# Attention step of a decoder kernel: part of a projection and the values' transpositions stand elsewhere in TensorE's program

## The chip, the cores and the metric

The kernel runs on one core of one Trainium2 chip. The metric is the device time of one execution in microseconds (us), as the median of several runs of the same program. The engines are TensorE (PE; its weight loads are shown as PEld), VectorE (DVE), ScalarE (ACT), GpSimd (POOL) and SyncE (SP, which issues the transfers). Each has its own instruction stream, and the streams meet in semaphores.

## The reference, cut to what matters

A decoder block on four batches of 512 x 512, with a layer normalisation after each of its three parts. Only the first part is touched by the change:

```python
q = rope((x @ Wq.T).reshape(B, L, 32, 64))      # 32 heads of queries
k = rope((x @ Wk.T).reshape(B, L, 8, 64))       # 8 heads of keys and values,
v = (x @ Wv.T).reshape(B, L, 8, 64)             # each used by 4 heads of queries
attn = einsum('bkgqd,bkld->bkgql', q, k) * SCALE
p = softmax(where(causal, attn, -inf))
out = einsum('bkgql,bkld->bkgqd', p, v)
x = layernorm(x + out @ Wo.T)
# then: quantised gated product with a side input (8-bit values), layernorm,
#       feed-forward with signed weights, layernorm
```

## The kernel before

The attention is cut into 16 steps. A step takes one head of keys and values (g modulo 8) and does two batches, b = 0 and b = 1; steps 0 to 7 do batches 0 and 1, steps 8 to 15 batches 2 and 3. In each batch four heads of queries follow, h = 0 to 3. So there are 128 heads, and (g, b, h) names one. Steps 1 to 5 are a loop in the program, the others are written out. From step 8 on the second part of the block (quantised products of the batches that are done) is laid between the attention's instructions by a table of slots; VectorE has most of it. After the attention comes the feed-forward part.

What TensorE does for head n is written out in order in `body` (L1922 to L1979). It begins with the transpositions of the probabilities' first two parts (4 tiles of 128 x 128 each, L1936 and L1937), and then computes two of the four row blocks of the next head's scores (L1939, L1940). A product for the output projection follows in most heads (`project_out`, L1942 and L1944), but not in heads (1, 0) and (1, 1) of a step, nor in step 0 before there is anything to project. Next are the third part of the probabilities (2 tiles, L1947), which needs the PSUM half of the first part free, and the other two row blocks of scores. Then comes the work that is named by h: at h = 0 the odd rows of the next queries' projection ("odd", 12 matmuls, L1953) and the reciprocals' transposition (`recips`), at h = 1 the transposition of the next values ("vT", 4 small matmuls, L1957) and, in b = 1, one output product, at h = 2 and h = 3 the keys' and values' projection and the even rows. Last is the product of probabilities and values (`values`, L1979).

Three waits of these instructions matter. The transpositions of a head wait until all its exponentials are done (`exped`, L1870), and those of the third part also for VectorE's subtraction on the first part (`p_lo`, L1869). A projection into the bank `m0` waits until the bank was read (`m0_read`, L1836).

Around it, for each head, ScalarE copies the output of the head before (L1272), copies the transposed probabilities' high part (L1265) and takes the exponentials of the next head (L1257). At (b, 1) it also copies the next queries' high parts (L1245) between the exponentials of row block 1 and those of row block 2, and then the values (L1251, L1252). VectorE takes the low parts (L1538), the row maxima (L1476), the sum of the output halves (L1484), and at h = 0, when `recips` is done, the normalisation (L1490), and with the odd rows the rotation (L1459, L1460). GpSimd has at (b, 0) and (b, 1) a fixed row of work: the key's low part (L1048, after ScalarE's L1240), the output's low part (L1087), the two rotations (L1053, L1054), and the queries' low parts (L1059).

```python
                        if h == 1 and nxt:
                            high_q(u + 1, (0, 1))
                        ...
                        if more:
                            exp(n + 1, (h + 1) % 2, 2)
                            exp(n + 1, (h + 1) % 2, 3)
```

## Time and profile before

| What | before |
|---|---|
| median of 3 runs | 1414.03 us (1411.48 to 1414.09) |
| the profiled execution, its own time | 1410.46 us |
| its span, first to last instruction | 1408.6 us |
| mean granted TensorE clock | 0.981 |
| busy PE / DVE / ACT / POOL | 92% / 72% / 64% / 56% of the span |
| transfers' share of 16 engines' time, both directions | about 25% |

The page gives busy shares as an average over the whole span. Between 100 and 500 us (steps 1 to 7) one step takes 63.5 us and repeats to about a tenth; between about 555 and 1100 us the steps carry the additional work and differ. A row of the timeline is one instruction, or several alike in a row; a matmul is pipelined, so that the next one can start before the modelled end of the one before. An idle time in square brackets is what the engine stood still just ahead of the row, and who released it.

### The profile page before, as it was taken

The page shows a single profiled execution, that of the slowest core. Times are in us where ns is not written, and L with a number is a line of the kernel's source. Part 1 is how long each engine was busy: PE and PEld are TensorE (multiplying, and loading weights), DVE is VectorE, ACT ScalarE, POOL GpSimd, SP SyncE. Part 2 cuts the span into 40 slices and gives each one's busy share as a digit, 9 for nine tenths or more (in the row PEclk, how much of TensorE's full clock was granted, in tenths as well). Part 3 has the DMA queues.
Part 4 walks back from the last instruction along what each step waited for, and adds up shares of the span by engine and source line. Part 5 has one row for each costly group of instructions (what it writes and reads, how often), then busy time and mean ns, then how long its engine had stood idle before and what let it go on. Part 6 is the DMA issues. An engine that isn't in the chain of part 4 may idle for free.

```text
span 1408.6 us, 25177 instructions
## 1 busy us (share of the span) xinstructions
PE 1293.1 (92%) x7101; PEld 1075.5 (76%) x7112; DVE 1012.7 (72%) x2491; ACT 904.2 (64%) x2140; POOL 783.6 (56%) x686
## 2 busy tenths in 40 slices
PE   3699999999999999989999999899998898999996
PEld 2578888887888877878887788788776675878784
DVE  3476777777777776888987888778896788965322
ACT  2477667677767776766775766677767764565332
POOL 3555565556555576545764557476661263746453
PEclk9899999999999999999999999999999998999998
DMA  4422222222222223233222222322223602100000
GB/s 176 151 68 71 76 52 60 52 65 54 69 62 71 71 59 90 83 90 83 61 69 61 68 61 53 91 54 68 54 60 121 239 16 75 45 16 30 1 30 30
DMA packets 54853, 98.78 MB, mean 70 GB/s; under 512 B 11744, under 2 KB 13792, under 8 KB 53728
## 3 DMA queue, kind: packets, MB, share of 16 engines
q1 hardware_dynamic: 54752, 97.57, 24.8%
q8 instruction: 47, 0.77, 0.2%
q14 instruction: 54, 0.44, 0.1%
HBM read 51.39 MB, written 4.19 MB: 39 GB/s over the span
## 4 chain that ended last, share of the span: by engine, by line
PE 75%; DVE 9%; ACT 6%; issue 5%; POOL 3%; DMA 1%; ACTq 0%; DVEq 0%; SPq 0%; POOLq 0%
PE m L1828 30%; PE ps_s L1828 9%; PE ps_o L1885 8%; PE m L2105 7%; PE ps_t L1873 7%; PE ps_s L2119 4%; PE ps_t L2119 3%; DVE pT_lo L1538 2%; PE m L1895 2%; ACT pT_hi L1265 2%; ACT probs L1257 1%; DVE o_sum L1490 1%; PE pc L1984 1%; DVE probs L1476 1%; POOL o_lo L1087 1%
## 5 line engine op out<-in xcount | busy, mean ns | idle before, releaser
L1257 ACT ACTIVATE probs<-probs,neg_max 128x128 f32<-128x128 f32 (+3 forms) x512 | 285.3, 559 | 151.8 <-DVE neg_max L1476 151.2
L1538 DVE TENSOR_TENSOR pT_lo<-ps_t,pT_hi 128x512 fp32r<-128x512 f32 (+1 forms) x384 | 220.7, 595 | 143.4 <-ACT pT_hi L1265 141.2
L1476 DVE CUSTOM_DVE_ANT_0 probs<-ps_s,mask 128x128 f32<-128x128 f32 (+3 forms) x512 | 228.2, 482 | 6.6 <-PE ps_s L1828 6.6
L1828 PE MATMUL ps_s<-k_st,q_st 128*128 128x256 f32 (+2 forms) x1024 | 232.3, 349 | 0.4 <-DVE neg_max L1476 0.4
L1873 PE MATMUL ps_t<-ident,probs 128*128 128x128 f32 x1280 | 185.5, 276 | 49.1 <-DVE pT_lo L1538 34.8
L1873 PEld LDWEIGHTS ps_t<-ident,probs 128*128 128x128 f32 x1280 | 146.8, 141 | 74.5 <-DVE pT_lo L1538 44.6
L1265 ACT ACTIVATE pT_hi<-ps_t 128x512 fp32r<-128x512 f32 (+1 forms) x384 | 186.1, 519 | 11.9 <-PE ps_t L1873 8.9
L1087 POOL TENSOR_TENSOR o_lo<-o_sum,o_hi 128x512 fp32r<-128x512 f32 x64 | 81.8, 1279 | 195.0 <-ACT o_hi L1279 194.9
L1885 PE MATMUL ps_o<-pT_hi,v_st 128*128 128x256 f32 (+2 forms) x512 | 168.7, 340 | 0.2 <-DVE o_sum L1484 0.2
L1136 POOL TENSOR_TENSOR hid_lo<-hid,hid_hi 128x512 fp32r<-128x512 f32 x64 | 83.0, 1297 | 133.7 <-ACT hid_hi L1441 133.6
L1885 PE MATMUL ps_o<-pT_lo,v_st 128*128 128x256 f32 (+2 forms) x512 | 155.4, 325 | 0.0
L1828 PEld LDWEIGHTS ps_s<-k_st,q_st 128*128 128x128 f32 x1024 | 152.8, 192 | 3.1 <-DVE neg_max L1476 0.6
L1272 ACT ACTIVATE o_part<-ps_o 64x512 f32<-64x512 f32 x128 | 75.9, 593 | 91.8 <-PE ps_o L1885 89.0
L1828 PE MATMUL m<-xT_hi,wqT_hi 128*128 128x512 f32 x256 | 102.6, 401 | 18.3 <-DVE xT_lo L1504 16.7
L1439 ACT ACTIVATE hid<-m,up_col 128x512 f32<-128x512 f32 x64 | 44.0, 688 | 110.9 <-PE m L2105 110.9
L1828 PE MATMUL m<-woT_hi,o_hi 128*128 128x512 f32 x256 | 105.3, 411 | 7.0 <-POOL o_lo L1087 5.2
L1885 PEld LDWEIGHTS ps_o<-pT_hi,v_st 128*128 128x128 f32 x512 | 97.3, 190 | 9.7 <-DVE pT_lo L1538 0.5
L1885 PEld LDWEIGHTS ps_o<-pT_lo,v_st 128*128 128x128 f32 x512 | 97.5, 190 | 7.7
L1828 PE MATMUL m<-xT_lo,wqT_hi 128*128 128x512 f32 x256 | 102.8, 402 | 0.0
L1828 PE MATMUL m<-xT_hi,wqT_lo 128*128 128x512 f32 x256 | 102.2, 399 | 0.0
L1828 PE MATMUL m<-woT_hi,o_lo 128*128 128x512 f32 x256 | 101.6, 397 | 0.0
L1828 PE MATMUL m<-woT_lo,o_hi 128*128 128x512 f32 x256 | 101.6, 397 | 0.0
(249 smaller groups left out, 3064.9 us busy)
## 6 DMA issues: line engine op xcount, KB each, us to landing
q_st<-q_tmp SPq DMA_DIRECT2D x512, 64.0 KB, 2.0
raw<-in_wq_t SPq DMA_DIRECT2D x32, 256.0 KB, 3.0
k_st<-k_st SPq DMA_DIRECT2D x64, 128.0 KB, 2.4
raw<-in_wo_t SPq DMA_DIRECT2D x32, 256.0 KB, 2.9
raw_b<-in_ffn_t SPq DMA_DIRECT2D x10, 512.0 KB, 6.8
y<-in_x_t SPq DMA_DIRECT2D x4, 1024.0 KB, 10.5
raw<-in_wkv_t SPq DMA_DIRECT2D x16, 256.0 KB, 3.8
y<-in_x SPq DMA_DIRECT2D x4, 1024.0 KB, 5.9
```

The source lines that it names most:

```text
L1087: pool.tensor_tensor(o_lo[:, buf, p, :], o_sum[:, :], f32(o_hi[:, buf, p, :]), ALU.subtract).then_inc(o_los, 1)
L1136: pool.tensor_tensor(hid_lo[:, n % 2, :], hid[:, n % 2, :], f32(hid_hi[:, n % 2, :]), ALU.subtract).then_inc(hid_los, 1)
L1257: act.activation(probs[:, h % 2, SO[i]:SO[i] + SW[i]], probs[:, h % 2, SO[i]:SO[i] + SW[i]], ACT.Exp, bias=neg_max[:, h % 2, i:i + 1], sca ...
L1265: act.activation(pT_hi[:, PT_FIRST[k]:PT_FIRST[k] + w, :], ps_t[:, (h + k) % 2, 0:P * w].rearrange("p (w c) -> p w c", c=P), ACT.Copy).the ...
L1272: act.activation(o_part[a:a + HD, :], ps_o[c:c + HD, :], ACT.Copy).then_inc(o_copied, 1)
L1476: dve.tensor_tensor_reduce(out=probs[:, h % 2, SO[i]:SO[i] + SW[i]], in0=ps_s[:, i % 2, 0:SW[i]], in1=mask[:, L - SW[i]:L], scale=-SCALE, ...
L1538: dve.tensor_tensor(pT_lo[:, d, :], ps_t[:, (h + k) % 2, 0:P * w].rearrange("p (w c) -> p w c", c=P), f32(pT_hi[:, d, :]), ALU.subtract).t ...
L1828: i = pe.matmul(dst, a, c, start=(j == 0), stop=(j == len(terms) - 1))
L1873: i = pe.transpose(ps_t[:, (h + k) % 2, P * c:P * (c + 1)], probs[:, h % 2, at:at + P], ident[:, :])
L1885: i = pe.matmul(ps_o[:, q0:L], v_st[:, buf, kt, v0:v0 + P], pT[:, blocks, :], start=(j == 0 and s == 0), stop=(j == 3 and s == 1))
L2105: i = pe.matmul(m0[:, :], w[:, P * k:P * (k + 1)], x2[:, b % 2, k, :], start=(k == 0 and x2 is xT_hi), stop=(k == KT - 1 and x2 is xT_lo))
L2119: i = pe.matmul(down_bank(t), hd[:, m % 2, P * t:P * (t + 1)], w[:, D:2 * D], start=(h == 0 and hd is hid_hi), stop=(h == HT - 1 and hd is ...
```

## The change

In the second batch of a step two pieces move ahead of the third part of the probabilities: in head (1, 0) the first 4 of the 12 matmuls of "odd", and in head (1, 1) the whole of "vT". `project` takes the part of its matmuls that it is to issue; only a part that begins at 0 waits for `m0_read`, and only one that ends the product signals `m0_full`. In batch b = 0, and for the other projections, the order is as it was. Nothing is added or removed, and the operands are the same.

```diff
-            def project(fill, b_next, what):
-                pe.wait_ge(m0_read, fill - 1)
+            def project(fill, b_next, what, part=slice(0, 3 * KT)):
+
+                if part.start == 0:
+                    pe.wait_ge(m0_read, fill - 1)
...
-                product(m0[:, :], terms).then_inc(m0_full, 1)
+                for j in range(part.start, part.stop):
+                    i = pe.matmul(m0[:, :], *terms[j], start=(j == 0), stop=(j == len(terms) - 1))
+                if part.stop == len(terms):
+                    i.then_inc(m0_full, 1)
...
+                        if (b, h) == (1, 0) and nxt:
+                            project(m0_fill(g, b, "odd"), 0, "odd", slice(0, KT))
+                        if (b, h) == (1, 1) and nxt:
+                            project(m0_fill(g, b, "vT"), 0, "vT")
                         if half == 1:
                             later("pe2", slot(g, b, h))
                         transpose_probs(n, h, 2)
...
                         if h == 0:
                             if nxt:
-                                project(m0_fill(g, b, "odd"), (b + 1) % HALF, "odd")
+                                project(m0_fill(g, b, "odd"), (b + 1) % HALF, "odd", slice(KT if b == 1 else 0, 3 * KT))
                             if prev:
                                 recips(*before(g, b), 1)
-                        if h == 1 and nxt:
-                            project(m0_fill(g, b, "vT"), (b + 1) % HALF, "vT")
+                        if (b, h) == (0, 1):
+                            project(m0_fill(g, b, "vT"), 1, "vT")
```

TensorE's program at head (0, 1, 0), that is in the second batch of step 0; `ps_t` with `probs` are transpositions of probabilities, `ps_s` scores, `m` the projection bank. Before:

```order
L1873 MATMUL ps_t<-ident,probs 128x128 x8
L1828 MATMUL ps_s<-k_st,q_st 128x256 x4
L1873 MATMUL ps_t<-ident,probs 128x128 x2
L1828 MATMUL ps_s<-k_st,q_st 128x384 x2
L1828 MATMUL ps_s<-k_st,q_st 128x512 x2
L1828 MATMUL m<-xT_hi,wqT_hi 128x512
L1828 MATMUL m<-xT_lo,wqT_hi 128x512
L1828 MATMUL m<-xT_hi,wqT_lo 128x512
```

The same place now, where L1856 is the line of the projection's matmuls and L1878 that of the transpositions:

```order
L1878 MATMUL ps_t<-ident,probs 128x128 x8
L1828 MATMUL ps_s<-k_st,q_st 128x256 x4
L1856 MATMUL m<-xT_hi,wqT_hi 128x512
L1856 MATMUL m<-xT_lo,wqT_hi 128x512
L1856 MATMUL m<-xT_hi,wqT_lo 128x512
L1856 MATMUL m<-xT_hi,wqT_hi 128x512
L1878 MATMUL ps_t<-ident,probs 128x128 x2
L1828 MATMUL ps_s<-k_st,q_st 128x384 x2
L1828 MATMUL ps_s<-k_st,q_st 128x512 x2
L1856 MATMUL m<-xT_lo,wqT_hi 128x512
L1856 MATMUL m<-xT_hi,wqT_lo 128x512
```

Four matmuls of 128 x 512 went ahead of the two transpositions, and the other eight stay where all twelve stood.

TensorE's program at the next head, (0, 1, 1), before; `k_tmp` holds the values that are transposed:

```order
L1873 MATMUL ps_t<-ident,probs 128x128 x8
L1828 MATMUL ps_s<-k_st,q_st 128x256 x4
L1873 MATMUL ps_t<-ident,probs 128x128 x2
L1828 MATMUL ps_s<-k_st,q_st 128x384 x2
L1828 MATMUL ps_s<-k_st,q_st 128x512 x2
L1841 MATMUL m<-ident,k_tmp 128x64 x4
L1828 MATMUL m<-woT_hi,o_hi 128x512
```

And now:

```order
L1878 MATMUL ps_t<-ident,probs 128x128 x8
L1828 MATMUL ps_s<-k_st,q_st 128x256 x4
L1843 MATMUL m<-ident,k_tmp 128x64 x4
L1878 MATMUL ps_t<-ident,probs 128x128 x2
L1828 MATMUL ps_s<-k_st,q_st 128x384 x2
L1828 MATMUL ps_s<-k_st,q_st 128x512 x2
L1828 MATMUL m<-woT_hi,o_hi 128x512
```

The four small transpositions moved from behind the scores to the place ahead of the third part. The other engines' programs are in the order of before.

## Rows read from the trace of the kernel before

**Rows 1.** The page's chain that ended last, by engine.

```profile
PE 75%; DVE 9%; ACT 6%; issue 5%; POOL 3%; DMA 1%; ACTq 0%; DVEq 0%; SPq 0%; POOLq 0%
```

**Rows 2.** Waits of PE: total us, times, longest.

```profile
PE ps_t L1873 <- DVE pT_lo L1538: 34.8, 38, 3.7
```

**Rows 3.** Timeline, PE, heads (4, 1, 0) to (4, 1, 2): start, us, engine, line.

```profile
340.06 0.72 PE L1828 MATMUL ps_s<-k_st,q_st 128*128 128x256 f32 x4
341.54 0.44 PE L1873 MATMUL ps_t<-ident,probs 128*128 128x128 f32 x2 [0.76 <-DVE pT_lo L1538]
341.74 1.09 PE L1828 MATMUL ps_s<-k_st,q_st 128*128 128x384 f32 x4
342.67 0.40 PE L1828 MATMUL m<-xT_hi,wqT_hi 128*128 128x512 f32 x1
...
345.48 0.60 PE L1895 MATMUL m<-ident,r_rep 128*128 128x128 f32 x4
...
349.49 0.44 PE L1873 MATMUL ps_t<-ident,probs 128*128 128x128 f32 x2 [0.76 <-DVE pT_lo L1538]
...
350.70 0.46 PE L1841 MATMUL m<-ident,k_tmp 64*128 64x64 f32 x4
351.09 0.50 PE L1828 MATMUL m<-woT_hi,o_hi 128*128 128x512 f32 x1
...
353.85 1.04 PE L1873 MATMUL ps_t<-ident,probs 128*128 128x128 f32 x8
```

**Rows 4.** Timeline, POOL, the same stretch.

```profile
346.41 1.29 POOL L1048 TENSOR_TENSOR k_st<-k_tmp,k_st 64x512 fp32r<-64x512 f32 x1 [2.02 <-ACT k_st L1240]
...
350.13 1.28 POOL L1054 TENSOR_TENSOR q_tmp<-q_tmp 128x512 f32<-128x512 f32 x1
```

**Rows 5.** Timeline, ACT, the same stretch.

```profile
353.25 0.18 ACT L1257 ACTIVATION_READ_ACCUMULATOR probs<-probs,neg_max 128x1 f32 x1
```

**Rows 6.** Timeline of ACT and of PE at head (4, 0, 2).

```profile
321.44 0.19 ACT L1257 ACTIVATION_READ_ACCUMULATOR probs<-probs,neg_max 128x1 f32 x1
...
321.68 1.09 PE L1873 MATMUL ps_t<-ident,probs 128*128 128x128 f32 x8 [0.39 <-ACT probs L1257]
```

**Rows 7.** Timeline of ACT and of PE at head (7, 1, 2).

```profile
546.49 0.19 ACT L1257 ACTIVATION_READ_ACCUMULATOR probs<-probs,neg_max 128x1 f32 x1
...
546.82 1.06 PE L1873 MATMUL ps_t<-ident,probs 128*128 128x128 f32 x8 [1.28 <-ACT probs L1257]
```

**Rows 8.** Timeline, POOL and DVE, heads (8, 1, 0) and (8, 1, 1).

```profile
603.05 1.29 POOL L1048 TENSOR_TENSOR k_st<-k_tmp,k_st 64x512 fp32r<-64x512 f32 x1 [2.02 <-ACT k_st L1240]
...
606.77 1.25 POOL L1054 TENSOR_TENSOR q_tmp<-q_tmp 128x512 f32<-128x512 f32 x1
...
602.75 0.69 DVE L1490 TENSOR_TENSOR o_sum<-o_sum,m 128x512 f32<-128x512 f32 x1 [0.62 <-PE m L1895]
...
604.78 3.52 DVE L1618 TENSOR_SCALAR y<-y,mv_n,norm_n 128x512 f32<-128x512 f32 x1
```

**Rows 9.** Timeline, PE, heads (8, 1, 1) and (8, 1, 2).

```profile
608.96 0.69 PE L1873 MATMUL ps_t<-ident,probs 128*128 128x128 f32 x2 [3.59 <-DVE pT_lo L1538]
...
616.21 1.04 PE L1873 MATMUL ps_t<-ident,probs 128*128 128x128 f32 x8
```

**Rows 10.** Windows: busy us of PE, PEld, DVE, ACT, POOL; PEclk, DMA share, GB/s.

```profile
609.00:616.00 7.00, 7.00 (x23) 5.46 (x24) 4.34 (x14) 4.26 (x13) 2.82 (x3) 0.53 0.26 58
```

**Rows 11.** Timeline, DVE, at heads (10, 1, 0) and (12, 1, 0).

```profile
741.15 3.52 DVE L1618 TENSOR_SCALAR y<-y,mv_n,norm_n 128x512 f32<-128x512 f32 x1 [0.15 <-DVE q_tmp L1460]
...
881.06 3.26 DVE L1591 TENSOR_TENSOR sm_b<-sm_b,bounds 128x4 f32<-128x4 f32 x1
```

**Rows 12.** Timeline, POOL and DVE, head (10, 0, 0) and (10, 0, 1).

```profile
706.27 1.28 POOL L1087 TENSOR_TENSOR o_lo<-o_sum,o_hi 128x512 fp32r<-128x512 f32 x1 [0.26 <-ACT o_hi L1279]
707.51 1.76 POOL L1053 TENSOR_TENSOR q_tmp<-q_tmp 128x512 f32<-128x512 f32 x1
...
706.88 1.23 DVE L1670 TENSOR_SCALAR xq<-xs 128x1024 bf16<-128x1024 f32 x1
```

## The prediction

> **What bounds the kernel now.** I read the chain of waits first. The reader is to see there that TensorE (PE) holds 75% of the span and VectorE and ScalarE together 15% [rows 1]: what shortens PE's stream counts, as long as it isn't held up by something else. The list of waits comes next. PE's largest wait is for the subtraction `pT_lo`, 34.8 us in 38 waits [rows 2]; it is the wait ahead of the third part of the probabilities, which the change fills. Then I read the timeline of one step of the loop, step 4, engine by engine. PE stands still for 0.76 us at 341.54 in head (1, 0) and for 0.76 us at 349.49 in head (1, 1), in the two places where no output product lies between the scores and the third part [rows 3]. The places are there in all 15 steps that have a next step. In steps 8, 10 and 12 the second one is far longer, 3.59 us in step 8 [rows 9].
>
> **Head (1, 0).** The last scores ahead of the gap start at 340.06 and take 0.72 us. The next instruction can follow some 0.16 us before their modelled end, as at 341.74 + 1.09 against 342.67, so at 340.62 [rows 3]. The twelve matmuls of "odd" take 345.48 - 342.67 = 2.81 us, 0.234 us each, four take 0.94 us. The third part starts at 341.56 instead of 341.54, which is nothing, and the reciprocals' transposition comes 0.92 us earlier, at 344.56. The new, earlier wait for `m0_read` costs nothing: VectorE read the bank in head (0, 3), ahead of the very `pT_lo` for which PE waits here anyway.
>
> **Head (1, 1).** "vT" stands from 350.70 to 351.09, and with the changes from and to another tile shape it costs 0.5 us [rows 3]. In the gap it costs nothing. Its wait is for VectorE's rotation, which again is ahead of this head's `pT_lo`. By PE's stream alone a step would be 0.92 + 0.50 = 1.42 us shorter.
>
> **What is late next.** That is the transposition at head (1, 2), which starts at 353.85 and needs all exponentials of its head. Their last instruction on ScalarE ends at 353.25 + 0.18 = 353.43 [rows 5]. At head (0, 2) PE did wait for this: the exponentials ended at 321.63 and PE began at 321.68, 0.05 us later, with 0.05 us more in the eight transpositions (1.09 against 1.04) [rows 3, 6]. So only 353.85 - 353.48 - 0.05 = 0.32 us of the 1.42 can be had, unless the exponentials come earlier too. They don't. Exponentials 2 and 3 are queued on ScalarE behind the two copies of L1245. The second of them needs GpSimd's L1054, which ends at 350.13 + 1.28 = 351.41, and the exponentials end 2.02 us later [rows 4, 5]: one copy and two exponentials, with no room between. L1054 is the fourth in a row without a hole that begins with L1048 at 346.41, after 2.02 us of waiting for ScalarE's L1240 [rows 4]. That copy is in head (1, 0), behind the exponentials of scores which the change doesn't move. So the chain from there to 353.43 stays, and the two PE gaps reappear in part at (1, 1) and (1, 2).
>
> **Ordinary steps.** The five loop steps give 0.32 us each, 1.6. The written-out steps 0, 6, 9, 13 and 14 I take to be alike except for the wait's end: in step 7 the exponentials ended at 546.68 and PE began at 546.82, 0.14 later [rows 7]. So they give 0.23 each, 1.15. Step 7 already waits 1.28 us there [rows 7] and gives 0. Step 11 I put at 0.3 without a row of its own, between 0 and 1.4. Together 3.05 us. Bounds: 0, if the freed time is all waited for, and 15 x 1.42 = 21 us, if nothing is late next; the value is near the low end since the exponentials' row decides it.
>
> **Steps 8, 10 and 12.** VectorE has an instruction of the second part of the block behind its rotation. In step 8 it starts at 604.78 and takes 3.52 us; the like is seen at 741.15 (3.52 us) and at 881.06, where four elements per partition take 3.26 us [rows 8, 11]. The first one ends 0.28 us after GpSimd's L1054 (608.02): it waited for GpSimd's row of additions to end. PE then starts the third part at 608.96 and (1, 2) at 616.21, 7.25 us apart where step 4 has 4.36 [rows 3, 9]. The clock's column says why: 0.53 of full speed from 609 to 616, that is, nearly all of it at the lower level of 1.2 GHz, after PE had stood still for 3.59 us [rows 9, 10].
>
> The change moves this instruction. The normalisation waited 0.62 us for PE's reciprocals until 602.75 [rows 8]. They come 0.9 us earlier, so it starts about 0.7 earlier, when VectorE is free, and the long instruction asks at about 604.08. GpSimd is then in L1048 (603.05 to 604.34), no longer in the next one. Which of the two engines gets its turn when an instruction of GpSimd ends? In the three steps GpSimd went on. At 706.88 VectorE asked during an L1087, was done at 708.11, and it was GpSimd's next addition, begun at 707.51, that took 1.76 us instead of about 1.25 [rows 8, 12]: there VectorE came first. What differs is that in the three losing cases the request fell into an instruction that itself followed another without a hole. The new request falls into L1048, which began after a wait [rows 8], as the L1087 of the winning case did [rows 12]. So I take it that VectorE gets its turn at 604.34.
>
> The Trainium skill (SBUF - State Buffer, Who interferes with whom) says that VectorE in a two-port mode, or with two SBUF inputs, and a reading GpSimd shut each other out, the later one blocked until the first instruction is over. By it VectorE would go on at the end of the one addition that it met; in step 8 it went on only at the end of the last, L1054 [rows 8]. For the changed kernel the rule gives the end of L1048, the forecast of this part.
>
> The price in step 8: the subtraction `pT_lo` is then no longer behind the long instruction, the third part starts near 605.6, and the gap at (1, 1) is about 1 us. The gap of 1.28 us in step 7 left the clock up: the eight transpositions behind it took 1.06 us, as at full speed [rows 7]. (1, 2) is bound by the exponentials: GpSimd's row ends at 608.02 + 0.2 for the turn given away; from there step 4 needs 353.43 - 351.41 = 2.02 us to the exponentials' end, plus 0.14: 610.4. Against 616.21 that is 5.8 us. Step 10 has the same pattern and more of VectorE's other work behind: 5.4 us. In step 12 the first of three short instructions gets its turn, but the second, 0.1 us behind, meets GpSimd's next one, which has no hole ahead. By the three losing rows it waits as before; what is left is "vT", 0.5 us. If it wins, it is 5.6 us. I take 0.5, the row of the same pair of instructions.
>
> **Sum.** 3.05 + 5.8 + 5.4 + 0.5 = 14.75 us. Against the profiled execution's own 1410.46 us that gives 1395.7. This execution was 3.6 us below the median of the runs, 1414.03; from the median the time is **1399.3 us**, the number I give. Its own range is 1396 to 1403.
>
> **Rivals.**
> - VectorE doesn't get its turn in steps 8 and 10. Then the third part stays at 608.96, the clock falls as before, and each of the three steps gives 0.5. Sum 3.05 + 1.5 = 4.6, time 1409.5. For it: three losses in just this row of additions [rows 8, 11]; and the request comes only 0.26 us before the end of L1048. Against: the winning row is the same pair L1087, L1053 [rows 12]. 20%.
> - It gets its turn in step 12 too: 19.85 us, 1394.2. 12%.
> - PE's stream is all that counts: 21 us or more, 1393 or below. Against it stand 0.42 us of slack at (1, 2) [rows 3, 5]. 3%.
> - The freed time is waited for elsewhere, and nothing in steps 8 to 12 moves: between 1412 and 1416, say 1413. It would need `pT_lo` of head (1, 1) or the output's low part to be bound by the same GpSimd row; I find 0.4 us and more of room. 9%.
> - Slower: the clock. The ordinary steps now have two waits close together, about 0.9 us at (1, 1) and 0.7 at (1, 2), where they had 0.76 at (1, 0) and (1, 1). If that makes the clock fall, a stretch of some 6.4 us at half speed as in step 8 loses 3.2 us. It decides from the second such step on (6.4 against 4.6 won); with three it is 1414 + 9.6 - 4.6 = 1419. Against it: step 7's 1.28 us left the clock up [rows 7]. 6%.
>
> **Chances.** The forecast has 50%, the rivals 20, 12, 3, 9 and 6. A change of about 0.2%, 2.8 us, is what the measurement can tell. Faster by more: 50 + 12 + 3 and 15 of the 20, so 80%; the same: 9 and the other 5, 14%; slower: 6%. The range is 1391 to 1411: it takes in the case without the turn and the one with all three.
>
> **What would show it.** In the changed profile: (1) in the loop steps the wait ahead of the third part in head (1, 0) is gone, and the projection's first four matmuls are there; (2) in head (1, 1) some 0.9 us of idle time remain in spite of "vT"; (3) (1, 2) begins with a wait of about 0.7 us for ScalarE's exponentials, and a loop step is 0.3 us shorter; (4) L1054 ends as long after L1048's start as before; (5) the instruction of 3.52 us is gone in steps 8 and 10, an addition of GpSimd there takes about 0.2 to 0.5 us longer, and the clock stays up. The forecast is wrong if the waits at (1, 2) are absent (then more is won), if 3.5 us instructions still stand in steps 8 and 10, or if the clock's column falls in an ordinary step.

## The result

The changed kernel takes **1406.45 us** (median of 6 executions, 1405.28 to 1407.80); the kernel before, on the same chip, 1412.00 (6, 1410.12 to 1414.09). The ratio is 0.9960, 95% interval 0.9947 to 0.9972. It is 5.55 us faster; the forecast was 14.75 us and 1399.3, within a range of 1391 to 1411.

| What | before | after |
|---|---|---|
| the profiled execution, its own time | 1410.46 us | 1407.77 us |
| its span | 1408.6 us | 1406.0 us |
| mean granted TensorE clock | 0.981 | 0.979 |

The page's chain that ended last, by engine, of after; [rows 1] is its counterpart:

```profile
PE 68%; DVE 11%; issue 8%; ACT 7%; POOL 4%; DMA 1%; DVEq 0%; ACTq 0%; SPq 0%; POOLq 0%
```

PE has lost 7 points; VectorE, ScalarE and GpSimd together have 4 of them, "issue" has 3. The list of PE's waits of after (total us, times, longest) names what it waits for:

```profile
PE ps_t L1878 <- DVE pT_lo L1538: 25.6, 23, 4.2
...
PE ps_t L1878 <- ACT probs L1257: 21.5, 29, 4.2
```

The wait for `pT_lo` fell from 34.8 us in 38 waits [rows 2] to 25.6 in 23: fifteen waits are gone, one per step, but the longest grew. The wait for the exponentials was 14.3 us in 19 before.

**An ordinary step.** Timeline of after, PE, heads (4, 1, 0) to (4, 1, 2):

```profile
340.37 0.40 PE L1856 MATMUL m<-xT_hi,wqT_hi 128*128 128x512 f32 x1
340.60 0.42 PE L1878 MATMUL ps_t<-ident,probs 128*128 128x128 f32 x2
...
346.75 0.46 PE L1843 MATMUL m<-ident,k_tmp 64*128 64x64 f32 x4
347.93 0.44 PE L1878 MATMUL ps_t<-ident,probs 128*128 128x128 f32 x2 [0.71 <-DVE pT_lo L1538]
...
352.49 1.09 PE L1878 MATMUL ps_t<-ident,probs 128*128 128x128 f32 x8 [0.63 <-ACT probs L1257]
```

The first gap of [rows 3] is filled, the second stays at 0.71 us in spite of "vT", and a wait of 0.63 us for the exponentials has come up at (1, 2), where there was none. From (0, 1, 0) to (7, 1, 0), seven steps, the transpositions that open a head come 2.55 us earlier than before, 0.36 us a step.

**Step 8.** Timeline of after, POOL, then DVE, heads (8, 1, 0) and (8, 1, 1):

```profile
600.99 1.28 POOL L1048 TENSOR_TENSOR k_st<-k_tmp,k_st 64x512 fp32r<-64x512 f32 x1 [2.02 <-ACT k_st L1240]
602.23 1.26 POOL L1087 TENSOR_TENSOR o_lo<-o_sum,o_hi 128x512 fp32r<-128x512 f32 x1
603.45 1.26 POOL L1053 TENSOR_TENSOR q_tmp<-q_tmp 128x512 f32<-128x512 f32 x1
604.67 1.26 POOL L1054 TENSOR_TENSOR q_tmp<-q_tmp 128x512 f32<-128x512 f32 x1
```

```profile
601.17 0.68 DVE L1460 TENSOR_TENSOR q_tmp<-m,cos_sb 128x512 f32<-128x512 f32 x1
602.00 4.21 DVE L1618 TENSOR_SCALAR y<-y,mv_n,norm_n 128x512 f32<-128x512 f32 x1
606.14 0.68 DVE L1538 TENSOR_TENSOR pT_lo<-ps_t,pT_hi 128x512 fp32r<-128x512 f32 x1
```

VectorE now asks at 602.00, while L1048 runs (600.99 to 602.27), as foretold. It isn't served at 602.27 but at the end of the whole row, 605.93, and needs 4.21 us where it needed 3.52 [rows 8]. PE's timeline of after shows what follows, in steps 8, 10 and 12:

```profile
606.87 0.69 PE L1878 MATMUL ps_t<-ident,probs 128*128 128x128 f32 x2 [4.11 <-DVE pT_lo L1538]
...
613.22 1.03 PE L1878 MATMUL ps_t<-ident,probs 128*128 128x128 f32 x8
...
742.17 0.66 PE L1878 MATMUL ps_t<-ident,probs 128*128 128x128 f32 x2 [3.71 <-DVE pT_lo L1538]
...
879.69 0.69 PE L1878 MATMUL ps_t<-ident,probs 128*128 128x128 f32 x2 [4.22 <-DVE pT_lo L1538]
```

and the window behind the first of these waits (busy us of PE, PEld, DVE, ACT, POOL; then PEclk) shows the clock mostly at its lower level, as in [rows 10]:

```profile
607.00:613.00 6.00, 6.00 (x19) 5.03 (x20) 4.25 (x14) 4.26 (x13) 2.82 (x3) 0.54 0.24 55
```

From (1, 0) to (1, 2) the three steps gave 0.92, 2.01 and 0.83 us. Step 10 gave more because the clock was at its lower level for half as long there, from 742.2 to 745.6 us, where it was from 745.2 to 752.0 before.

**Step 15.** Up to (14, 1, 2) the profile of after is 7.22 us ahead of that of before. In step 15, which the change doesn't touch, 4.7 us go again, and at (15, 1, 3) 2.49 us are left. Two windows of after say where, and a third stretch at the lower level, from 1049.4 to 1052.8 us, lies ahead of them:

```profile
1066.00:1070.00 4.00, 4.00 (x14) 3.36 (x14) 1.05 (x2) 0.90 (x1) 0.59 (x1) 0.57 1.01 414
1091.00:1094.00 3.00, 3.00 (x14) 2.81 (x13) 0.69 (x1) 0.75 (x2) 1.04 (x1) 0.53 1.04 423
```

In the profile of before the clock stayed up at these places, with the same waits of PE ahead of them, for VectorE's `y` of L1499: 1.81 and 1.86 us ahead of the first window, 1.81 and 1.85 then, and 2.39 us ahead of the second in both. Ahead of the third stretch PE waited 2.08 us, and 2.10 then.

### The profile page after: what moved, and what is told of

It is laid out like the page before. It is cut to its first block, busy times and chain, and to the rows that moved or that the text cites. A ratio compares the mean times of both kernels' runs of the same rounds, so it can differ in the third digit from the quotient of the medians.

```text
span 1406.0 us, 25188 instructions
## 1 busy us (share of the span) xinstructions
PE 1292.3 (92%) x7112; PEld 1077.6 (77%) x7112; DVE 1012.9 (72%) x2491; ACT 902.2 (64%) x2140; POOL 783.0 (56%) x686
## 4 chain that ended last, share of the span: by engine, by line
PE 68%; DVE 11%; issue 8%; ACT 7%; POOL 4%; DMA 1%; DVEq 0%; ACTq 0%; SPq 0%; POOLq 0%
PE m L1856 16%; PE m L1828 10%; PE ps_s L1828 8%; PE m L2114 7%; PE ps_o L1890 7%; PE ps_t L1878 7%; PE ps_s L2128 4%; PE ps_t L2128 3%; DVE probs L1476 2%; ACT probs L1257 2%; DVE pT_lo L1538 2%; PE m L1900 2%; ACT pT_hi L1265 2%; DVE o_sum L1484 1%; POOL o_lo L1087 1%
## 5 line engine op out<-in xcount | busy, mean ns | idle before, releaser
L1878 PE MATMUL ps_t<-ident,probs 128*128 128x128 f32 x1280 | 186.1, 276 | 47.2 <-DVE pT_lo L1538 25.6
L1878 PEld LDWEIGHTS ps_t<-ident,probs 128*128 128x128 f32 x1280 | 147.6, 141 | 73.5 <-DVE pT_lo L1538 34.3
L1265 ACT ACTIVATE pT_hi<-ps_t 128x512 fp32r<-128x512 f32 (+1 forms) x384 | 186.2, 519 | 12.9 <-PE ps_t L1878 9.9
L1087 POOL TENSOR_TENSOR o_lo<-o_sum,o_hi 128x512 fp32r<-128x512 f32 x64 | 81.7, 1277 | 195.2 <-ACT o_hi L1279 195.2
L1856 PE MATMUL m<-xT_hi,wqT_hi 128*128 128x512 f32 x256 | 102.8, 401 | 18.8 <-DVE xT_lo L1504 17.2
L1856 PE MATMUL m<-xT_lo,wqT_hi 128*128 128x512 f32 x256 | 102.6, 401 | 0.0
L1856 PE MATMUL m<-xT_hi,wqT_lo 128*128 128x512 f32 x256 | 102.1, 399 | 0.0
```

What stands on the lines that cost most here:

```text
L1087: pool.tensor_tensor(o_lo[:, buf, p, :], o_sum[:, :], f32(o_hi[:, buf, p, :]), ALU.subtract).then_inc(o_los, 1)
L1265: act.activation(pT_hi[:, PT_FIRST[k]:PT_FIRST[k] + w, :], ps_t[:, (h + k) % 2, 0:P * w].rearrange("p (w c) -> p w c", c=P), ACT.Copy).the ...
L1856: i = pe.matmul(m0[:, :], *terms[j], start=(j == 0), stop=(j == len(terms) - 1))
L1878: i = pe.transpose(ps_t[:, (h + k) % 2, P * c:P * (c + 1)], probs[:, h % 2, at:at + P], ident[:, :])
```

## The experiments

Each time stands beside the kernel before on the same chip; medians, ratio with 95% interval.

### Which part does what

> The changed kernel once more, unaltered, beside the kernel before, so that the others of this group can be read against it. In its profile the loop steps' gain (0.36 to 0.4 us each, held back by the exponentials at head (1, 2)) should repeat to 0.1 us. Open is the last step with attention, step 15: there the first profile of the changed kernel lost 3.3 us again, with the clock at half speed in three stretches in which the kernel before had full speed. Theory 1, the fall belongs to this kernel's timing: it is there again, and the median is 1406 to 1407. Theory 2, it differs from execution to execution: it is not there, and a profile without it ends 3 to 5 us earlier than the first one, near 1403.

1406.12 us, ratio 0.9969 (0.9957 to 0.9980). The fall in step 15 is there again, from 1047.5, 1064.6 and 1088.5 us on. In none of the 13 executions of the changed kernel is the mean clock above 0.979.

Only the four matmuls of "odd" (e1), only "vT" (e2). Each cut is short and shows the lines that go, first of e1, then of e2; what they moved stands again where it stood before:

```diff
-                        if (b, h) == (1, 1) and nxt:
-                            project(m0_fill(g, b, "vT"), 0, "vT")
```

```diff
-                        if (b, h) == (1, 0) and nxt:
-                            project(m0_fill(g, b, "odd"), 0, "odd", slice(0, KT))
```

> Only the four matmuls of the odd projection move (head (1, 0)); the values' transpositions stay behind the scores. Theory 1, the exponentials and GpSimd's row decide at head (1, 2): there is only 0.42 us of room, the 0.92 us won at (1, 0) are more than that, so an ordinary step wins the same 0.3 to 0.4 us as with both parts, and there is a wait at (1, 2) of about 0.1 to 0.2 us; ratio to the kernel before 0.997. Theory 2, TensorE's own stream decides: 0.92 of 1.42 us, some two thirds of what both parts win.

> Only the values' transpositions move (head (1, 1)); the odd projection stays whole. Theory 1: the 0.5 us won are again more than the 0.42 us of room at head (1, 2), so an ordinary step wins 0.3 to 0.4 us, as much as both parts together; in steps 8, 10 and 12, where TensorE is not held at (1, 2), it wins 0.5 us, and the time is 2 to 4 us below the kernel before. Theory 2, TensorE's own stream decides: 0.5 of 1.42 us, a third of what both parts win, and e1 and e2 add up.

e1: 1410.37 us, ratio 0.9996 (0.9987 to 1.0006). e2: 1402.91, ratio 0.9944 (0.9925 to 0.9964). Over the same seven steps in which both parts gave 0.36 us a step, e1 alone gives 0.35 and e2 alone 0.30: the exponentials at (1, 2) hold the step, so the two don't add up. In steps 8, 10 and 12 e1 gives 0.5, 0.2 and 0, e2 2.2, 3.2 and 1.0: with "vT" alone the normalisation isn't earlier, and the long instructions stay at 3.5, 3.5 and 3.3 us. In e2's profile the clock stays up in step 10; in a second profile of the same kernel (e16, below) it stays up in step 8 instead, and the three give 3.2, 2.0 and 1.9, so the single figures belong to the execution. The part "odd" is what makes the long instructions ask sooner and wait longer: 4.2, 4.2 and 3.8 us in e1. With it the change as a whole is slower than "vT" alone, 1406.12 against 1402.91 us.

### What the three long instructions cost

The table that gives out the second part's work is changed in three places, in slots 4, 20 and 36, so that the instruction stands ahead of the normalisation:

```diff
-    4 dve1 N0.norm2
-    4 dve2 N0.norm3
+    4 dve1 N0.norm2 N0.norm3
```

in the changed kernel (e3), in the kernel before (e4) and in the one with "vT" alone (e9).

> The changed kernel, and three pieces of VectorE's additional work (third normalisation row of batch 0 in step 8, of batch 1 in step 10, the scale in step 12) stand ahead of the normalisation of the attention's output instead of behind the rotation, where they waited 3.3 to 4.2 us for GpSimd. Theory 1, the port that VectorE and GpSimd share makes the long instruction, TensorE's gap of 4 us and the fall of the clock: the three long rows are gone (0.5 us or less each), the clock stays up in these steps, and they are 4.9, 3.5 and 4.9 us shorter than in the changed kernel, together 13 us, near 1393. Theory 2, the long instruction only hides another wait for GpSimd (the row of L1048, L1087, L1053, L1054 before the next queries' low parts): TensorE's gap shrinks but the head (1, 2) starts less than 2 us earlier in each, together under 6 us.

> The kernel before with only the three pieces of VectorE's additional work ahead of the normalisation (steps 8, 10, 12), TensorE's order untouched. Theory 1, the long instructions behind GpSimd's row cost the same with either order: head (1, 2) starts some 5.7, 5.3 and 5.9 us earlier in steps 8, 10 and 12 than in the kernel before, together 17 us, ratio 0.988, and there is no fall of the clock in step 15, as in the other kernels whose odd projection stays whole. Theory 2, the changed order is needed for it (the normalisation waits for TensorE until 602.75 in the kernel before, so the pieces find less room): under 12 us.

> The values' transpositions moved as in the change, the odd projection whole, and the three pieces of additional work moved. Theory 1, the gains add: 17 us from the three steps, 0.33 us in each of 11 ordinary steps, no fall of the clock in step 15: 1389 to 1391. Theory 2, the odd projection's four matmuls are needed once VectorE is free in steps 8, 10 and 12: not below the e3 kernel's 1392.4.

e3: 1392.41 us, ratio 0.9856 (0.9835 to 0.9878). e4: 1397.77, 0.9903 (0.9884 to 0.9922). e9: 1392.59, 0.9869 (0.9848 to 0.9891). Against before the three steps come down by 6.0, 6.1 and 6.1 us in e3, by 5.7, 5.5 and 5.8 in e4. So the price that the forecast put on the wait, PE's gap and the clock together, 5.8 and 5.4 us, was about right. What failed is that the change takes them away. In both e4 and e9 the clock fell in step 15, which wasn't expected where "odd" stands whole; it cost them about 3 us.

### The exponentials at (1, 2)

In e5 ScalarE does, in head (1, 1), exponentials 2 and 3 of the next head ahead of its two copies of L1245. The cut has two places:

```diff
-                        if h == 1 and nxt:
+                        if (b, h) == (0, 1):
                             high_q(u + 1, (0, 1))
...
                             exp(n + 1, (h + 1) % 2, 3)
+                        if (b, h) == (1, 1) and nxt:
+                            high_q(u + 1, (0, 1))
```

> The changed kernel, and in head (1, 1) ScalarE's two copies of the next queries stand behind exponentials 2 and 3 instead of ahead of them. Theory 1, at head (1, 2) TensorE waits for exponentials that wait for GpSimd's row through these copies: the wait of 0.63 us goes, an ordinary step is up to 1.0 us shorter than in the changed kernel, in all 8 to 10 us. Theory 2, the exponentials are bound by the chain of subtraction and row maxima before them: the wait shrinks by less than 0.3 us and the time falls by 3 us or less.

1412.7 us, ratio 1.0010 (0.9997 to 1.0023). The timeline of PE at (4, 1, 1) and (4, 1, 2) has no wait for ScalarE any more; this list of idle times is whole between 350 and 362 us:

```profile
350.29 0.44 PE L1880 MATMUL ps_t<-ident,probs 128*128 128x128 f32 x2 [0.70 <-DVE pT_lo L1540]
...
357.85 0.44 PE L1880 MATMUL ps_t<-ident,probs 128*128 128x128 f32 x2 [0.61 <-DVE pT_lo L1540]
```

So the queue on ScalarE is what holds (1, 2), as the prediction said: e5 comes from (1, 0) to (1, 2) 0.97 us faster than the kernel before, the changed kernel 0.41. But all of it is lost between (1, 2) and (1, 3), 1.1 us in each loop step, so that a step is 0.1 us longer than before. The second line above shows most of it, a wait of 0.61 us ahead of the third part of (1, 2), where the changed kernel has none. The same queue makes it: with the copies behind the exponentials ScalarE begins the high part of the transposed probabilities (L1265) 2.17 us after (1, 2) begins, at 356.47, where in the changed kernel it is 1.12 us. Later, e5's profile loses 3.9 us against before in one head of step 14, with a wait of 2.10 us and the clock at its lower level from 1024.1 to 1027.5 us, and 1.6 us in step 15.

### Step 15's clock

e10 is the changed kernel with "odd" whole in step 14; e12 and e13 are e3 with five and ten matmuls more in (13, 0, 2), e14 the changed kernel with five:

```diff
+                for j in range(more):
+                    pe.matmul(m0[:, :], *terms[0], start=True, stop=True)
```

> The changed kernel, but in step 14 the odd projection stays whole (its twelve matmuls behind the scores). All three profiles of kernels with four matmuls ahead had the clock at half speed in three stretches of step 15, none without did, with the same waits of TensorE (2.1, 1.8, 1.85, 2.4 us) in both. Theory 1, the last gap that is filled, in step 14, decides whether the waits of step 15 bring the clock down: here it stays up and the kernel is 3 to 5 us faster than the changed one, about 1402. Theory 2, it hangs on the time since something earlier (step 13, or the start): the clock falls here too, and the time is 1406 to 1407.

> The table with the three edits of e3_slots in the changed kernel (1392.4 us there), and in step 13 five matmuls more of the keys' and values' projection of (13, 0, 2), about 1.1 us of TensorE's time; they change no result. Theory 1 (whether TensorE's clock falls in step 15 depends only on when the waits of step 15 come, not on what the projections' order is): with everything from step 13 on 1.1 us later the fall near 1052 and 1077 us is gone or moved; if gone, the time is 1392.4 + 1.1 - 4.6 = about 1389; if it stays, 1393.5. Theory 2 (it depends on what TensorE does in steps 14 and 15, which is unchanged here): the fall stays at the same instructions, 1393.5.

> As e12_slots_late5 with ten matmuls more instead of five, about 2.1 us. Theory 1 (only when the waits come): the fall is at other instructions or gone in at least one of the two; gone gives 1392.4 + 2.1 - 4.6 = 1390. Theory 2 (what TensorE does in steps 14 and 15): the fall stays at the same instructions, 1394.5.

> The changed kernel (1406.3) with the five matmuls more in (13, 0, 2). Theory 1 (only when the waits of step 15 come): the fall at 1066.6 and 1091.2 us is gone or moved; gone gives 1406.3 + 1.1 - 4.7 = about 1402.7, no slower than without the extra work. Theory 2 (what TensorE does in steps 14 and 15): the fall stays at the same instructions, 1407.4.

They took 1406.02, 1393.95, 1396.32 and 1407.02 us, and all four profiles have the fall, e10 and e13 in three stretches, e12 and e14 in two of them. The matmuls made everything from (13, 0, 3) on 1.19 us (five) and 2.34 us (ten) later, up to step 15, and the fall stayed. Neither a filled gap of step 14 nor such a shift decides. Then kernels already seen were looked at again:

> The kernel before, once more, for another profile of it. Theory 1 (the fall of TensorE's clock in step 15 belongs to the single execution): the profile may show it, the more so if this execution takes more than the 1410.5 us of the first at a clock under 0.981; with the fall it would be about 1413 to 1414 us. Theory 2 (it belongs to the kernel): no fall in step 15 whatever the time.

> The same kernel as e2_vt_only, once more. Theory 1 (the falls belong to the single execution): its executions spread again over some 1398 to 1406 us, with a mean clock between 0.978 and 0.986 that goes with the time, and the profile shows falls at other places than the first. Theory 2 (they belong to the kernel): the same falls in the profile (544.9, 606.8, 877.3 us and none in step 15), about 1401 us.

> The same kernel as e3_slots, once more, as the fastest so far (1392.4 us, ratio 0.9856). Theory 1 (the fall in step 15 belongs to the single execution): most executions at 1392 to 1393.5 us and a clock of 0.985, one in four or so at about 1387 and 0.988. Theory 2: all at 1392 to 1393.5.

The kernel before took 1412.0 us this time, and its windows in step 15 are

```profile
1071.00:1074.00 3.00, 3.00 (x12) 2.65 (x11) 0.69 (x1) 0.12 (x1) 0.00 (x0) 0.56 1.02 418
1095.00:1099.00 4.00, 4.00 (x20) 3.79 (x19) 0.91 (x2) 1.80 (x3) 1.27 (x1) 0.57 1.01 413
```

where its first profile shows full speed:

```profile
1071.00:1074.00 3.00, 2.71 (x14) 2.37 (x15) 1.59 (x4) 1.44 (x3) 0.61 (x1) 1.00 1.03 423
1095.00:1099.00 4.00, 3.85 (x26) 3.06 (x24) 2.03 (x4) 2.43 (x5) 1.29 (x1) 1.00 0.96 392
```

Same program, same waits. From (15, 0, 3) to (15, 1, 3) the second profile loses 2.5 us against the first. The kernel with "vT" alone (1402.9 us, ratio 0.9935, 0.9918 to 0.9951) has the fall in its second profile and had none in its first, and lacks the one in step 8 that it had; in step 10 it has one that it had not. e3 again, as e17 (1391.25, 0.9852, 0.9836 to 0.9869), shows the reverse: the window of its second profile

```profile
1040.00:1060.00 20.00, 15.35 (x101) 13.39 (x102) 13.63 (x37) 14.52 (x36) 4.64 (x5) 1.00 0.58 188
```

is at full speed throughout, where its first fell from 1052.1 to 1055.5. The executions of e2 range from 1398.24 us at a mean clock of 0.986 to 1406.48 at 0.978. So the fall belongs to the single execution: it is in one of two profiles each of before, of "vT" alone and of e3, in both of the changed kernel, and in the one profile of every other variant (e1, e4, e5, e9, e10, e12, e13, e14, e18, e19). Theory 1 of these runs stands. The odds may differ by kernel, since the changed kernel showed it each time; what sets them stays open.

### Who gets the turn

p1 and p2 compute nothing of the reference. In each trial GpSimd runs a row of four instructions like those of the kernel's row (called additions here, though most subtract), and VectorE asks once, at various moments, for an instruction with all operands in SBUF, as the long ones of the kernel have. What differs is what the additions wait for. The core of p2 on GpSimd:

```python
                for k, c in enumerate(kind):
                    if c == "f":
                        pool.wait_ge(filled, n_fill[t])
                    elif c == "m":
                        pool.wait_ge(set_d, 6 - k)
                    elif c in "ap":
                        pool.wait_ge(acted, n_act[t])
                    pool.tensor_tensor(row_out[:, k + 1, :], row_a[:, k + 1, :], row_b[:, k + 1, :], ALU.subtract).then_inc(row_done, 1)
```

> A kernel of its own, nothing of the reference is computed (x is copied to the output). 77 trials, one after the other: GpSimd runs a row of four additions like the row L1048, L1087, L1053, L1054 (64x512, then three of 128x512), VectorE meanwhile runs one to four instructions that read PSUM and then one whose operands all lie in SBUF, as L1618 (128x512), in the last 22 trials as L1591 (128x4). In 'plain' no instruction of the row waits for anything; in 'met' each has a wait that was met long before; in 'late' the second and third wait for VectorE's instruction ahead of the long one; in 'acts' the first two wait for copies of ScalarE as in the kernel's row that lost; in 'pause' the second one's copy comes so late that GpSimd stands still ahead of it. Theory A (a turn at the next boundary, as 20 of the kernels' rows show it at L1087 to L1053): in every trial VectorE's instruction ends about 0.3 to 0.6 us after the end of the addition that it met, so that none is longer than some 1.8 us. Theory B (a gapless row whose conditions are all met keeps the port): in plain and met it ends 0.28 us after the end of the whole row, as at 602.00 of the changed kernel, up to 5.2 us after it asked; in late and pause only those that ask behind the break are so. Theory C (it is the moment in the addition at which VectorE asks): within one kind some offsets get their turn at the next boundary and others wait through the row.

Two trials of p1, the same but for one wait. Timeline of POOL and DVE, a trial where no addition waits for anything:

```profile
9.74 1.26 POOL L74 TENSOR_TENSOR row_out<-row_a,row_b 64x512 f32<-64x512 f32 x1
10.96 1.49 POOL L81 TENSOR_TENSOR row_out<-row_a,row_b 128x512 f32<-128x512 f32 x1
...
9.75 0.42 DVE L119 TENSOR_TENSOR fill_out<-ps_f,fill_in 128x256 f32<-128x256 f32 x1 [3.69 <-POOL row_out L89]
10.09 1.25 DVE L121 TENSOR_SCALAR ask_out<-ask_in,sm_in 128x512 f32<-128x512 f32 x1
```

and one where the second and third wait for VectorE's `fill_out`:

```profile
126.00 1.26 POOL L74 TENSOR_TENSOR row_out<-row_a,row_b 64x512 f32<-64x512 f32 x1 [0.45 <-DVEq L117]
...
129.66 1.25 POOL L89 TENSOR_TENSOR row_out<-row_a,row_b 128x512 f32<-128x512 f32 x1
...
126.01 0.42 DVE L119 TENSOR_TENSOR fill_out<-ps_f,fill_in 128x256 f32<-128x256 f32 x1 [0.17 <-DVE ask_out L121]
126.35 4.85 DVE L121 TENSOR_SCALAR ask_out<-ask_in,sm_in 128x512 f32<-128x512 f32 x1
```

Both ask 0.35 us after the first addition's start. The first is done at 11.34, 0.34 us behind that addition, and it is GpSimd's next one that takes 1.49 us. In the second the wait is met at 126.43, while the first addition runs, and VectorE is done at 131.20, 0.29 us behind the end of the row, 130.91. In p1 all 33 trials without waits, or with waits met long before, are served at the next boundary, whatever the moment and also inside the second and third addition of a row without a hole. Theory B of p1 falls: a gapless row as such keeps nothing. In 'late' 4 of 11 trials wait to the row's end, in 'acts' 9 of 11 and with four elements per partition 8 of 11, in 'pause' none. So theory A falls. In each of these 21 a wait of the row was met while the addition ahead ran; in the others of 'late' it was met after the first addition, and in those of 'acts' VectorE was done about when the row began. Theory C falls with 'plain' and 'met', where no moment loses.

> A kernel of its own like p1_port_rows, nothing of the reference is computed. 95 trials in 19 kinds by 5 moments at which VectorE asks. A kind is three letters, what the second, third and fourth addition of GpSimd's row wait for: n nothing, m something met long before, f VectorE's instruction just ahead of the one that asks, a a copy of ScalarE that ends while the first addition runs, p a third copy that ends only after it (so that GpSimd stands still). Theory A (one wait that is met while the addition ahead of it runs is enough to keep VectorE out until the row ends): fnn, ann, ffn, aan, afn wait up to 5 us like 'late' and 'acts' of p1_port_rows, nnn and mmm get their turn at the next boundary, and in nfn and nnf VectorE loses the boundary ahead of the waiting instruction only. Theory B (it takes two such waits one behind the other): fnn and ann get their turn at the next boundary, ffn, aan, afn and fff don't. Theory C (the wait must be that of the second instruction, the first that GpSimd's queue takes up behind a start after a standstill): fnn, ann, fmm lose, nfn, nff, mfn win.

| Kind (what additions 2, 3, 4 wait for) | Trials that wait to the row's end |
|---|---|
| nnn, mmm | none of 10 |
| fnn, ffn, fnf, fff, fmm: second's wait met while the first runs | the 2 of 5, each, in which it is met then |
| the same kinds, met only after the first ended | none of 15 |
| ann, aan | the 9 of 10 where the copy ended at 0.53 us |
| nfn, nff, mfn: third's met while the second runs | the 2 of 5, each, in which it is met then |
| afn: second's met while the first runs | 4 of 5; in the fifth the third's came after the second had ended, and VectorE was served in that hole |
| nnf, naf: fourth's met while the third runs | the 1 of 5, each, in which it is met then |
| the p kinds: GpSimd stood still ahead of the second | none of 20 |

In all of these VectorE asked behind, or at most 0.2 us ahead of, the moment at which the wait was met (0.4 us in one trial of p1). One such wait is enough, and it holds for the later boundaries too: in kind ann the second addition's wait was met at 0.53 us, VectorE asked only at 2.42 us, inside the second addition, and waited 2.80 us until the fourth was over. In naf the third addition's wait was met while the first ran, not the second, and VectorE was served. That is theory A, with two corrections: VectorE is kept out to the row's end, also in nfn, and it is served in the p kinds, where a third addition's wait met while the second runs keeps nobody out.

Then in the kernel itself. e18 and e19 make L1048 wait, in steps 8, 10 and 12, for what L1087 would wait for, so that nothing of L1087's is left to be met while L1048 runs. L1048 itself starts later by that; the trials show that the moment of asking alone decides nothing:

```diff
+                            if isinstance(g, int) and g in (8, 10, 12) and b == 1:
+                                pool.wait_ge(o_his, (u - 1) * 2 + 2)
                             low_k(u + 1, (b + 1) % 2)
```

(In e19 the added wait is for `q_prod`, L1053's, which comes after L1087's, so that in e19 both are met ahead of the row.)

> The changed kernel; in the second batch of steps 8, 10 and 12 GpSimd waits for L1087's operand (o_hi) already ahead of L1048, so that L1048 starts some 0.45 us later. Theory 1 (VectorE is kept out because L1087's wait is met while L1048 runs): the long instructions of 4.21, 4.22 and 3.81 us are gone, VectorE gets its turn at the end of L1048, PE's waits of 4.11, 3.71 and 4.22 us shrink to about 1 us and the clock stays up; (8, 1, 2) comes 4.3 us earlier than in the changed kernel, (10, 1, 2) about 3.2, (12, 1, 2) about 4.4, in all 12 us, 1394.5 us (1390 where an execution has no fall in step 15). Theory 2 (something else about this row, its place in the step or what stands behind it): the long instructions stay and each of the steps is 0 to 0.45 us longer, 1406 to 1407.5 us.

> The changed kernel; in the second batch of steps 8, 10 and 12 GpSimd waits for L1053's operand (q_prod, which comes after L1087's) already ahead of L1048, so that L1048 starts some 0.9 us later and nothing in the row is met while the row runs. Theory 1: VectorE gets its turn at the end of L1048; the row and with it the exponentials are 0.4 us later than in e18_ohi_first, so about 1395.7 us. Should e18_ohi_first not help and this one do, it is L1053's wait that matters. Theory 2: 1406 to 1409 us.

e18: 1395.3 us, ratio 0.9883 (0.9860 to 0.9906). e19: 1395.43, 0.9893 (0.9873 to 0.9912). Timelines of e18, POOL, DVE and PE:

```profile
600.63 1.27 POOL L1048 TENSOR_TENSOR k_st<-k_tmp,k_st 64x512 fp32r<-64x512 f32 x1 [2.54 <-ACT o_hi L1281]
601.86 1.51 POOL L1087 TENSOR_TENSOR o_lo<-o_sum,o_hi 128x512 fp32r<-128x512 f32 x1
...
601.12 1.12 DVE L1620 TENSOR_SCALAR y<-y,mv_n,norm_n 128x512 f32<-128x512 f32 x1
602.16 0.68 DVE L1540 TENSOR_TENSOR pT_lo<-ps_t,pT_hi 128x512 fp32r<-128x512 f32 x1
...
602.90 0.44 PE L1880 MATMUL ps_t<-ident,probs 128*128 128x128 f32 x2 [1.04 <-DVE pT_lo L1540]
...
607.99 1.06 PE L1880 MATMUL ps_t<-ident,probs 128*128 128x128 f32 x8 [1.17 <-ACT probs L1259]
```

and the window 602 to 610 of e18:

```profile
602.00:610.00 8.00, 5.94 (x35) 5.22 (x36) 6.90 (x20) 6.21 (x17) 6.91 (x6) 1.00 0.38 83
```

L1048 starts 0.5 us later, and in exchange VectorE, which asks 0.78 us before its end, is served at its end: 1.12 us instead of 4.21. L1087 takes 1.51 us instead of 1.26 for the turn given away; PE waits 1.04 us, and the clock stays up. (8, 1, 2) comes 4.30 us earlier than in the changed kernel, (10, 1, 2) 3.34, (12, 1, 2) 3.1; 4.3, 3.2 and 4.4 were expected (in step 12 PE still waited 2.20 us, and the clock fell from 870.6 us). Against the kernel before steps 8 and 10 are 5.3 us shorter each, where the forecast had 5.8 and 5.4: the added wait buys what the forecast had promised from the change alone. In step 8 of e18 `q_prod` is met while L1048 runs, two additions ahead of the one that waits for it, and VectorE is served, as in naf.

## Why the prediction was wrong

**Ordinary steps: right in the mechanism, a little low in size.** 0.32 us each were forecast for the loop steps and 0.36 came. The first four marks were found: no wait at (1, 0), 0.71 us left at (1, 1), a wait of 0.63 at (1, 2), and 5.0 us from L1048's start to L1054's end as before. Step 7 gave 0, as forecast. Steps 0, 6, 9, 13 and 14, put at 0.23 each, gave 0.2 to 0.4, and step 11 gave 0.5, so that together 3.9 us came for 3.05. Not even e5, which removed the wait at (1, 2), gained from it: the same queue then held the head's third part.

**Steps 8, 10 and 12: the step "VectorE gets its turn at 604.34" failed**, and with it the terms 5.8 and 5.4, which measured 0.92 and 2.01; the third, 0.5, measured 0.83. The reason given was that the three losing requests fell into an instruction that followed another without a hole, and the new one would not. Trials nnn and mmm refute it: requests inside such instructions were served at the next boundary. What the losing rows had in common was another thing, and it was in the trace: ScalarE's L1279, for which L1087 waits, ends while L1048 runs. Timeline of ACT, step 8, before and then after:

```profile
603.47 0.63 ACT L1279 ACTIVATE o_hi<-o_sum 128x512 fp32r<-128x512 f32 x1 [0.49 <-DVE o_sum L1490]
...
600.81 0.62 ACT L1279 ACTIVATE o_hi<-o_sum 128x512 fp32r<-128x512 f32 x1
```

Before it ends at 604.10, within L1048's 603.05 to 604.34 [rows 8], and it does so in steps 10 and 12 as well. The change left that as it was (601.43, within 600.99 to 602.27), so VectorE lost again, and asking earlier it waited 0.7 us longer.

The first rival, no turn in these steps, with 4.6 us and 20%, was the case that came. That 5.55 us lie near its 4.6 is partly luck. In the profiles the change had won 7.6 us by the end of step 14, 3.8 in the three steps, where the rival had 1.5, and 3.9 in the others; then step 15 took back 4.7. And 2.0 of the 7.2 us by which the time itself was missed come from the base: the forecast started from a median of three runs, 1414.03, and six gave 1412.00.

**The Trainium skill's rule** (SBUF - State Buffer, Who interferes with whom), an exclusive lock whose loser is blocked until the other's instruction is over, was told beside this step and made it look safer. It agrees with the 33 served trials of p1 and with e18. It disagrees with the 4.21 us from 602.00 in the changed kernel, and with the 31 trials of p2 that wait to the row's end, where VectorE is kept out for up to three more instructions; the measurement decides.

**The winning row of [rows 12]** was read as the model for the new one. It is like the p kinds: GpSimd had stood 0.26 us ahead of L1087, the second of its row. That it is served, though L1053's wait was met while L1087 ran, agrees with the p kinds. Why a standstill ahead of the second instruction differs from one ahead of the first (L1048 had stood 2.02 us) stays open.

**The clock.** The last rival, a fall in ordinary steps because of two waits close together, didn't come about in the changed kernel: nothing falls between 50 and 600 us. It isn't excluded either: in step 7 the clock fell in the profiles of e1 (from 539.9 us, after a wait of 1.60) and e2 (from 544.8, after waits of 0.36 and 1.91), which cost e2 1.2 us. In the second profile of e2's kernel it stayed up after waits of 0.36 and 1.94. That two executions of one kernel differ by 2 to 5 us through the clock in step 15 was absent from the forecast, which took the profile of before, without the fall, for what the kernel does. In the pair of profiles it hides two thirds of the gain, in the medians less, since it comes in some of before's executions too.

## What to carry to other kernels

Where VectorE loses to a row of GpSimd, look at each instruction of the row for what it waits for and whether that arrives while the one ahead runs. Here that kept VectorE out to the end of the row, and a wait moved ahead of the row, half a microsecond of idle GpSimd, was worth 11 us. Better still was to have nothing there to be served: the work of VectorE moved out of the row's reach in three slots gave 14 us on top of the change and 14 without it, more than the two PE gaps that the change went for. Before a gain in one pair of profiles is read off, a second profile of the same kernel can show which clock falls don't belong to the kernel.

## What the hardware showed that was not expected

- VectorE, asking during a row of GpSimd for an instruction with all operands in SBUF, took up to 5.27 us, through four additions, when one of their waits was met while the addition ahead ran, and at most 1.64 us when none was; alone it takes 0.54. The exception is a row in which GpSimd had stood still ahead of the second addition: there all 20 trials of p2 were served, the four among them in which the third's wait was met while the second ran included. With four elements per partition it is the same: 4.80 us against 1.18, and 0.15 alone.
- The granted clock fell or stayed up in one and the same program after the same waits of 1.81 and 1.84 to 1.85 us: 0.56 from 1071 to 1074 us in one execution of the kernel before, 1.00 in the other. In step 7 a wait of 1.28 us left it up in the kernel before [rows 7], and in step 8 one of 1.04 in e18.
